# The second residual add moves to TensorE, and its product runs one slot later, with its followers

## What was changed

The identity matrix times `xf` is accumulated into the bank of `w2a` ahead of the product, so the bank holds the sum. The add on VectorE goes, the statistics and the third norm read the bank itself, and the bank is held until the norm is done. In the plan `w2a` and `w2b` go from slots 9 and 10 of TensorE to 10 and 11, `c2_zstats` from 12 to 13, `c2_rs` from 12 to 14, `c2_n3` from 14 to the end of 15, and `c2_gb` from 14 to 15. The last step and the tail are put in another order, and the tail's banks are chosen anew. The tail's own halves (chunks 6 and 7) keep their add on VectorE. In the diff the list of semaphores, which loses `c2_z2`, and the same wait in a function of the tail (`t_xf`) are left out.

```diff
@@ -222,9 +222,9 @@
                 ["mask_1"],
                 ["wx", "mask_2"],
                 ["a_tr"],
+                [],
                 ["w2a"],
-                ["w2b"],
-                ["ld", "c1_tr"],
+                ["ld", "w2b", "c1_tr"],
                 ["mix"],
                 ["skip"],
                 ["c2_o1", "w1_0"],
@@ -245,8 +245,8 @@
                 ["c1_xf"],
                 ["c1_xfT", "dt_act"],
                 ["c2_xm"],
-                ["c2_n3"],
-                ["c2_tanh", "w1_0"],
+                [],
+                ["c2_tanh", "w1_0", "c2_n3"],
             ],
             "dve": [
                 [],
@@ -261,8 +261,8 @@
                 ["c1_xstats"],
                 [],
                 [],
+                [],
                 ["c2_zstats"],
-                [],
                 [],
                 [],
             ],
@@ -279,10 +279,10 @@
                 ["c1_xrs"],
                 ["S"],
                 [],
+                [],
+                ["dx"],
                 ["c2_rs"],
-                ["dx"],
                 ["c2_gb"],
-                [],
             ],
             "sync": [
                 [],
@@ -316,45 +316,45 @@
 
         LAST = {
             "pe": ["mix@5", "w1_2@4", "c2_o1@5 c2_ohT@4", "c1_wout@6", "mask_0@4 c2_score@5", "mask_1@4 mask_2@4", "w1_0@5",
-                   "w1_1@5 c2_ohT@5", "w1_2@5", "w2a@4", "w2b@4", "c1_tr@6 mask_0@5", "mask_1@5 mask_2@5", "skip@7", "",
+                   "w1_1@5 c2_ohT@5", "w1_2@5", "mask_0@5", "mask_1@5 mask_2@5", "c1_tr@6 w2a@4", "w2b@4", "skip@7", "",
                    ""],
             "act": ["w1_1@4", "c2_xm@5 c1_xs@6", "w1_2@4", "c2_ohT@4 c2_n4@3 c2_tanh@5", "", "mask_0@4", "mask_1@4 mask_2@4",
-                    "c1_n@6 w1_0@5", "w1_1@5 c2_ohT@5", "w1_2@5", "", "c1_xf@6", "c1_xfT@6 mask_0@5",
-                    "mask_1@5 mask_2@5 c2_n3@4", "", ""],
+                    "c1_n@6 w1_0@5", "w1_1@5 c2_ohT@5", "w1_2@5", "mask_0@5", "c1_xf@6 mask_1@5 mask_2@5", "c1_xfT@6",
+                    "", "c2_n3@4", ""],
             "dve": ["", "c2_gstats@3 c2_oh@4", "gate@6", "", "", "c1_rr@6", "c2_oh@5", "", "", "c1_xstats@6", "", "",
-                    "c2_zstats@4", "", "", ""],
+                    "", "c2_zstats@4", "", ""],
             "pool": ["", "c2_grs@3", "", "", "c2_out@3", "c1_rs@6 hm_0@4", "hm_1@4", "c1_x1@6", "hm_2@4", "c1_xrs@6", "", "",
-                     "c2_rs@4 hm_0@5", "", "", ""],
+                     "hm_0@5", "c2_rs@4", "", ""],
             "sync": ["", "c_load3@7", "", "c_load4@7", "c2_out@3", "c_load5@7", "", "c_load6@7", "", "c_load7@7", "", "",
                      "", "", "", ""],
         }
 
         TAIL = {
-            "pe": """y14 y15 mix:0 wout:0 wout:1 o1:0 w01:0 score:0 w22:0 w2a@5 w2b@5 ohT:0 m01:0 m2:0 tr:0 w2:0 mix:1
-                tr:1 o1:1 w01:1 score:1 mix:2 mix:3 ohT:1 w22:1 m01:1 m2:1 o1:2 o1:3 score:2 score:3
+            "pe": """y14 y15 mix:0 wout:0 wout:1 w2a@5 w2b@5 o1:0 w01:0 w22:0 score:0 tr:0 ohT:0 mix:1 m2:0 m01:0 tr:1
+                w01:1 w22:1 o1:1 w2:0 score:1 mix:2 mix:3 ohT:1 o1:2 o1:3 m2:1 m01:1 score:2 score:3
                 w2:1 ohT:2 w22:2 w22:3 m2:2 m01:2 ohT:3 w01:2 w01:3 m2:3 m01:3 w2:2 w2:3""".split(),
-            "act": """xm:0 c2_n4@4 tanh:0 h01:0 n1:0 n1:1 h2:0 ohTc:0 xf:0 xfT:0 xf:1 xm:1 xfT:1 tanh:1 c2_n3@5 h01:1 xm:2
-                ohTc:1 h2:1 xm:3 tanh:2 tanh:3 c2_n4@5 n3:0 ohTc:2 h2:2 h2:3 ohTc:3 h01:2 h01:3 n3:1
+            "act": """c2_n4@4 xm:0 n1:0 n1:1 tanh:0 h01:0 xf:0 h2:0 xfT:0 xf:1 ohTc:0 xm:1 c2_n3@5 tanh:1 h01:1 xfT:1 h2:1
+                xm:2 n3:0 xm:3 ohTc:1 tanh:2 tanh:3 c2_n4@5 ohTc:2 h2:2 h2:3 ohTc:3 h01:2 h01:3 n3:1
                 n4:0 n4:1 n3:2 n3:3 n4:2 n4:3""".split(),
-            "dve": """c2_gb@4 c2_gstats@4 gate:0 gate:1 rr:0 rr:1 oh:0 x1:0 x1:1 hm01:0 hm2:0 c2_zstats@5 oh:1 c2_gb@5
-                c2_gstats@5 z:0 hm2:1 hm01:1 oh:2 oh:3 z:1 hm2:2 g:0 hm2:3 hm01:2 hm01:3 g:1 z:2 z:3
+            "dve": """c2_gb@4 c2_gstats@4 gate:0 gate:1 rr:0 rr:1 x1:0 x1:1 oh:0 c2_zstats@5 hm2:0 hm01:0 c2_gb@5 z:0 oh:1
+                c2_gstats@5 hm2:1 hm01:1 oh:2 oh:3 z:1 hm2:2 g:0 hm2:3 hm01:2 hm01:3 g:1 z:2 z:3
                 out:0 out:1 g:2 g:3 out:2 out:3""".split(),
-            "pool": """hm_1@5 hm_2@5 c2_grs@4 c2_out@4 r1:0 r1:1 r2:0 r2:1 c2_rs@5 c2_grs@5 r3:0 c2_out@5 r3:1 r4:0 r4:1
+            "pool": """hm_1@5 c2_grs@4 hm_2@5 c2_out@4 r1:0 r1:1 r2:0 r2:1 c2_rs@5 r3:0 c2_grs@5 c2_out@5 r3:1 r4:0 r4:1
                 r3:2 r3:3 r4:2 r4:3""".split(),
             "sync": "c2_out@4 c2_out@5 store:0 store:1 store:2 store:3".split(),
         }
         TAIL_BANK = {
-            "mix": (0, 2, 3, 2),
-            "wout": (1, 0),
-            "o1": (2, 2, 5, 2),
-            "w01": (3, 0, 5, 0),
-            "score": (1, 2, 3, 1),
-            "w22": (2, 3, 3, 1),
+            "mix": (0, 2, 2, 1),
+            "wout": (1, 2),
+            "o1": (1, 3, 2, 1),
+            "w01": (2, 2, 5, 0),
+            "w22": (3, 1, 3, 0),
+            "score": (1, 0, 2, 0),
+            "tr": (2, 4),
             "ohT": (1, 0, 2, 3),
-            "m01": (1, 0, 4, 2),
-            "m2": (2, 4, 2, 1),
-            "tr": (3, 0),
-            "w2": (1, 0, 0, 1),
+            "m2": (1, 0, 2, 1),
+            "m01": (3, 3, 4, 2),
+            "w2": (5, 1, 0, 1),
         }
         LATE = [(CHUNKS - 1, 0), (CHUNKS - 1, 1)]
         PAIRS = [(CHUNKS - 2, 0), (CHUNKS - 2, 1), (CHUNKS - 1, 0), (CHUNKS - 1, 1)]
@@ -729,13 +729,13 @@
             def c1_xf(n, par):
                 wait(act, "c1_xrs", n)
                 wait(act, "c1_tr", n - 1)
-                wait(act, "c2_z2", n - 3)
+                wait(act, "c2_w2", n - 3)
                 norm(xf[:, n % 3], x1[:, n % 4], 2, "c1_xf")
 
             def c2_n3(n, par):
                 wait(act, "c2_rs", n)
                 wait(act, "c2_gb", n - 1, 1)
-                norm(n3, z2, 3, "c2_n3")
+                norm(n3, tok("w2a"), 3, "c2_n3")
 
             def c2_n4(n, par):
                 wait(act, "c2_grs", n)
@@ -1086,11 +1086,8 @@
 
             def c2_zstats(n, par):
                 wait(dve, "c2_w2", n)
-                wait(dve, "c2_n3", n - 1)
-                nc.vector.tensor_tensor(z2[:, :, :], tok("w2a"), xf[:, n % 3], ALU.add).then_inc(s["c2_z2"], 1)
-                wait(dve, "c2_z2", n)
                 wait(dve, "c2_rs", n - 1)
-                stats(n, z2, 3, "c2_stats", "c2_mv")
+                stats(n, tok("w2a"), 3, "c2_stats", "c2_mv")
 
             def c2_gstats(n, par):
                 wait(dve, "c2_gb", n)
@@ -1445,11 +1442,13 @@
                 def piece_(n, par):
                     if part == 0:
                         wait(pe, "c2_hm", n)
-                        take("w2a", "c2_z2", n)
+                        take("w2a", "c2_n3", n)
+                        nc.tensor.matmul(W["w2a"][:, :], ident[:, :], xf[:, n % 3, :, :].rearrange("p i d -> p (i d)"),
+                                         start=True, stop=False)
                     for t in (0, 1) if part == 0 else (2, 3):
                         for j in range(GROUPS):
                             last = nc.tensor.matmul(tok("w2a")[:, t, :], hm[:, j, t * 128:(t + 1) * 128], w2[:, j, :],
-                                                    start=(j == 0), stop=(j == GROUPS - 1))
+                                                    start=False, stop=(t == NT - 1 and j == GROUPS - 1))
                     last.then_inc(s["c2_w2"], 1)
                 return piece_
```

More of the change, by code:

```diff
@@ L180, in build @@
             c2_mix c2_xm c2_o1 c2_tanh c2_score c2_oh c2_ohT_mm c2_ohT c2_w1 c2_h c2_mask c2_msb c2_hm
-            c2_w2 c2_z2 c2_stats c2_mv c2_rs c2_n3 c2_gb c2_gstats c2_gmv c2_grs c2_n4 c2_out
+            c2_w2 c2_stats c2_mv c2_rs c2_n3 c2_gb c2_gstats c2_gmv c2_grs c2_n4 c2_out
             t_gate t_wout t_rr t_r1 t_n1 t_x1 t_r2 t_xf t_tr t_xfT t_mix t_xm t_o1 t_tanh t_score t_oh t_ohT t_ohTc
```

## The program it belongs to

```python
def attn(x):                                   # state-space layer, d_inner 256, 16 states
    xn = x * rsqrt(mean(x*x) + 1e-6) * g
    x_s, z = split(xn @ W_in.T)
    xc = silu(causal_conv4(x_s) + conv_b)
    B, C, log_dt = split(xc @ W_x.T)           # 16, 16, 1
    dt = softplus(log_dt @ W_dt.T + b_dt)
    h[t] = exp(dt * A) * h[t-1] + dt * B * xc  # per channel and state
    y = (sum_s h * C + xc * D) * silu(z)
    return x + y @ W_out.T

def ffn(x):                                    # 9 paths of width 32, one is chosen per token
    xm = mix3(x)                               # over the neighbours in time
    h = xm @ W1[p] + b1[p];  paths = h @ W2[p] + b2[p]
    scores = tanh(xm @ Wo1 + bo1) @ Wo2 + bo2
    return LN_affine(x + paths[argmax(scores)], gamma, beta)

x = x + LN(attn(LN(x)))
x = x + LN(ffn(LN(x)))
```

## Baseline

| | us |
|---|---|
| median of 3 runs (lowest, highest) | 579.89 (579.4, 581.43) |
| profiled execution, its own time | 579.15 |
| its span | 577.4 |
| VectorE busy in the span | 546.2 (95%) |
| TensorE busy | 498.6 (86%) |
| GpSimd busy | 470.0 (81%) |
| ScalarE busy | 375.4 (65%) |
| identity product of a residual with a bank (L1375), each | 0.592 |

### Profiler output for the unedited kernel

How to read it: one execution, slowest core, us unless ns; L and a number is a source line. 1 busy time by engine, 2 the same in 40 slices (tenths; PEclk the granted TensorE clock), 3 DMA queues, 4 the chain that set the end, 5 groups by cost and what they waited for, 6 DMA issues and landing times.

```text
span 577.4 us, 6481 instructions
## 1 busy us (share of the span) xinstructions
PE 498.6 (86%) x1555; PEld 240.2 (42%) x1555; DVE 546.2 (95%) x1004; ACT 375.4 (65%) x663; POOL 470.0 (81%) x446
## 2 busy tenths in 40 slices
PE   4889679867887999889997999989997999888892
PEld 3334224323343445354443545354444544344661
DVE  6599999999999999989999999999999999999686
ACT  2977763778458655947677846957676756561573
POOL 6187886798689968799898999899898997978543
PEclk9989999999999999979999999989997999799997
DMA  4251231123212322122221131212222222100001
GB/s 98 56 188 53 99 119 70 42 75 110 74 73 75 105 78 67 43 73 76 74 92 56 59 111 49 84 67 91 74 91 75 64 97 68 65 1 0 20 18 38
DMA packets 27589, 41.43 MB, mean 72 GB/s; under 512 B 5718, under 2 KB 19232, under 8 KB 27552
## 3 DMA queue, kind: packets, MB, share of 16 engines
q1 hardware_dynamic: 26752, 40.75, 21.5%
q10 hardware_dynamic: 800, 0.27, 0.2%
HBM read 38.65 MB, written 2.36 MB: 71 GB/s over the span
## 4 chain that ended last, share of the span: by engine, by line
PE 38%; DVE 20%; issue 17%; ACT 14%; POOL 8%; DMA 1%; DVEq 0%; ACTq 0%; POOLq 0%
PE y_ps L1470 14%; DVE h L1120 11%; PE w_ps L1337 7%; ACT decay L854 5%; DVE bu_ps L1112 4%; POOL prod L654 3%; PE w_ps L1402 2%; PE w_ps L1423 2%; PE w_ps L1451 2%; PE b_ps L1461 2%; POOL hm L641 2%; PE y_ps L1395 1%; DVE st L1026 1%; ACT L854 1%; PE w_ps L1379 1%
## 5 line engine op out<-in xcount | busy, mean ns | idle before, releaser
L654 POOL TENSOR_TENSOR prod<-h,csb 128x1024 f32<-128x1024 f32 x128 | 301.6, 2358 | 45.0 <-issue 29.3
L1470 PE MATMUL y_ps<-prod,ident 128*128 128x512 f32 x512 | 248.4, 611 | 2.1 <-DVE yg L1057 1.1
L854 ACT ACTIVATE decay<-dt,nega 128x512 f32<-128x512 f32 x256 | 168.1, 715 | 9.1 <-DVE h L1120 8.8
L1470 PEld LDWEIGHTS y_ps<-prod,ident 128*128 128x128 f32 x512 | 100.6, 197 | 90.2 <-issue 82.5
L1112 DVE TENSOR_TENSOR bu_ps<-b_ps,dx 128x512 f32<-128x512 f32 x128 | 86.5, 676 | 2.7 <-PE b_ps L1461 2.1
L1112 DVE TENSOR_TENSOR b_ps<-b_ps,dx 128x512 f32<-128x512 f32 x128 | 88.0, 688 | 0.3 <-POOL dx L598 0.3
L1120 DVE TENSOR_TENSOR_SCAN h<-decay,carry,bu_ps 128x512 f32<-128x512 f32 x64 | 81.3, 1271 | 0.0
L1120 DVE TENSOR_TENSOR_SCAN h<-decay,carry,b_ps 128x512 f32<-128x512 f32 x64 | 80.3, 1254 | 0.0
L1120 DVE TENSOR_TENSOR_SCAN h<-decay,bu_ps 128x512 f32<-128x512 f32 x64 | 77.4, 1210 | 0.1
L1461 PE MATMUL b_ps<-S,sel 99*128 99x512 bf16 x126 | 50.1, 398 | 30.6 <-DVE h L1120 29.0
L1120 DVE TENSOR_TENSOR_SCAN h<-decay,b_ps 128x512 f32<-128x512 f32 x64 | 76.4, 1194 | 0.0
(11 more groups left out here) (222 smaller groups left out, 672.2 us busy)
## 6 DMA issues: line engine op xcount, KB each, us to landing
csb<-c_rows SPq DMA_DIRECT2D x64, 512.0 KB, 3.6
xa<-in_L_attn_x_dram SPq DMA_DIRECT2D x8, 256.0 KB, 5.0
xres<-in_L_attn_x_dram SPq DMA_DIRECT2D x8, 256.0 KB, 4.7
out_dram<-ob SPq DMA_DIRECT2D x6, 256.0 KB, 2.5
out_dram<-ob SPq DMA_DIRECT2D x4, 128.0 KB, 1.8
win_n<-in_L_attn_W_in_dram ACTq DMA_DIRECT2D x1, 256.0 KB, 4.2
c_rows<-coef SPq DMA_DIRECT2D x8, 32.0 KB, 1.6
w<-in_L_ffn_W_dram SPq DMA_DIRECT2D x3, 48.0 KB
```

The costliest lines, as they stand in the source:

```text
L654: last = nc.gpsimd.tensor_tensor(prod[:, u % RING, :, :], h[:, u % RING, :, :], cbc, ALU.mult)
L854: nc.scalar.activation(decay[:, place, i, :], dt[:, par, i, :], ACT.Exp, scale=nega[:, i, u:u + 1]).then_inc(s["decay_ready"], 1)
L1470: last = nc.tensor.matmul(y_ps[i][:, :], ident[:, :], prod[:, u % RING, i, :], start=(u == 0), stop=(u == NS - 1))
```

## On the chip

Slower: a run takes 1.1% more time than it did.

The changed kernel takes 585.60 us (median of 6 runs, 583.59 to 588.0) against 579.64 us before, a ratio of 1.0107 with a 95% interval of 1.0071 to 1.0142. It is slower by 6 us, outside the range of 575.0 to 581.3.

A forecast was written before the change was run, and what follows sets the result against it. VectorE was taken to bound the steps. From 579.9 us, the four steps add 0.1 (saving turned into a wait for GpSimd's shift), chunk 4 and the tail take off 1.4: 578.5 us, rounded, range 575.0 to 581.3.

The forecast's parts named there:

- VectorE bounds the steps: In the four rearranged steps VectorE was taken to set the time, busy 63.42 us of 65.
- The add and the wait for the second half go, 1.5 to 1.6 us a period: VectorE's 0.69 us add and its wait of up to 0.90 us go: 1.6 us in the second period, 1.5 in the fourth.
- TensorE takes 0.59 us more but is not waited for, and works where it had stalled: One 0.59 us identity product per chunk on TensorE, busy 60.59 of 65 us, would fill its stall on the last masked rows.
- The add itself is a gain of 0.7 us a chunk: Moving the residual add to TensorE would save VectorE 0.69 us in each of the four steps.
- The scale and shift, one product later on GpSimd, turn the saving into a wait of 2.4 and 1.6 us: GpSimd's shift comes 2.35 us later; VectorE waits 2.4 us in the second period, whose step lengthens 0.8, the fourth 0.1.
- Chunk 4 and the tail give 1.4 us: In the tail, chunk 4, with scale and shift on VectorE, gives -0.7 us, and chunk 5 in new order an estimated -0.7.
- The strongest way to be slower, a third norm that comes too late for GpSimd, at 582.5 us: Norm late in ScalarE's slot 15: GpSimd, then VectorE, waits some 1 us more per period, 582.5 us; slower had chance 0.15.

## Afterwards

### Why the prediction was wrong

The main cause of the loss is the order on TensorE in one slot. The second half of the product with the masked rows, which VectorE's statistics need, was put behind the small product `ld`, which waits for GpSimd's split coefficients S. TensorE stood idle there for 2.5, 1.1, 1.3 and 0.9 us in the four steps, with the half ready to run behind the wait. The half, and the spreads of B after it, came late to VectorE. With the half put ahead of that wait and nothing else changed the kernel took 581.8 us instead of 585.6 (ratios to before 1.0037 and 1.0107, intervals apart), and VectorE's waits for the half and for the next spread were gone in all four steps.

In what follows a period is one of the four steps in which the moved pieces run for chunks 0 to 3.

- **VectorE bounds the steps.** Right: it kept 95% of the span before, and each wait it got lengthened a step.
- **The add and the wait for the second half go, 1.5 to 1.6 us a period.** The add went. The wait did not: it fell from 0.90 only to 0.62 us in the second period, and was 1.46 in the last step, where there had been none. The statistics moved one slot later, but so did the product, which by itself brings the half no nearer. Only three of the four periods had such a wait to lose.
- **TensorE takes 0.59 us more but is not waited for, and works where it had stalled.** This is the step that failed. VectorE had waited for TensorE before, 0.90 us for the second half in the prediction's own rows. The term was also too small: 0.59 us is one of the two instructions that the trace shows for an identity product, and the whole took 1.02 to 1.32 us. The prediction took TensorE's busy time of 60.6 us in 65 for slack, and the end of one stall for a gain. The stall of 3.4 us in front of the masked rows became a wait of 2.35 us for VectorE and 1.11 us for S, and all the moved work then stood behind them. VectorE's waits for spreads from 200 to 500 us came to 4.5 us in 8 places, against 1.6 in 2. Moving the slots with every add left on VectorE took 584.5 us (1.0106, the whole loss).
- **The add itself is a gain of 0.7 us a chunk.** Not so as TensorE's queue stood. With the residual of four chunks alone moved to TensorE, in the old slots, the kernel took 581.8 us against 579.2: its identity product ran behind the wait for the masked rows, partly at the lower clock, and VectorE waited 1.8 to 3.0 us for the next spread. Issued ahead of that wait it cut those waits to at most 0.8 us and left the stretches that the change touches 2.6 us shorter than before, though the time, 581.0 us (ratio 0.9997 to 1.0041), shows no gain.
- **The scale and shift, one product later on GpSimd, turn the saving into a wait of 2.4 and 1.6 us.** The mechanism is right, the size was hidden: the waits were 1.05 us each, as VectorE came late from its waits for TensorE. With the half ahead of the wait for S they were 2.08 and 1.78 us, near the sum, and the four periods, from slot 9 of a step to slot 2 of the next, were -0.90, +0.57, -0.12 and +0.10 us against before, where the prediction had -0.95, +0.8, +0.15 and +0.1. Its arithmetic of the steps thus held once TensorE was in time. Moving the inverse root, the third norm and the scale and shift alone took 581.1 us, 1.9 more than before, though its trace shows only 0.3 us of that in the steps. Putting them back in the changed kernel gave nothing (586.6 us): VectorE then waited for TensorE instead, up to 1.99 us.
- **Chunk 4 and the tail give 1.4 us.** Wrong. The last step got 0.85 us longer (25.16 against 24.31), as its second half also came late. The tail showed no gain: with the old tail's order in the changed kernel the time was 586.2 us, and where the clock held, a tail of the old order took 51.9 us and one of the new 52.1.
- **The strongest way to be slower, a third norm that comes too late for GpSimd, at 582.5 us.** In part. GpSimd waited 2.16 us for the norm in the first period and 0.48 in the third, not some 1 us in each, and VectorE waited 1.07 and 1.01 us behind it. It followed from TensorE's order: with the half put ahead of the wait for S, GpSimd waited for no norm. ScalarE has a piece ahead of the norm for which it waits for TensorE, 2.92 us in the first period and 2.14 after that exchange.

What stays open is some 2 us of the 6. The parts that the change touches explain 3.85: the four periods and the end of the last step. The ten traces go by the clock in mid tail, ahead of TensorE's last matmul: five with none of it at the lower level took 51.9 to 52.7 us, one with about 3.4 us at it 53.4, four with about 6.8 us 55.3 to 55.6. Short and long ones occur with both tail orders. What decides it was not tested, and the medians cannot be split in this way, as each kernel has one trace.

### What to carry to other kernels

In an engine with a fixed order, the place of a piece relative to each wait counts for more than its slot: issue work whose inputs are ready ahead of an instruction that waits, not behind it, as one exchange was worth some 4 us here. A busy share below 100% is not slack where the engine's idle time lies in waits that the moved work ends up behind; add up its queue from the last point where it caught up to the piece that the bottleneck needs. When one wait is removed, look which wait stands next: here the shift, the spreads and the second half took turns.

### What was not expected of the hardware

A wait of TensorE can cost twice. With the add alone moved, after an idle time of 3.4 us, its clock went to the lower level, and the first half of the product took 2.77 us instead of 1.50, the identity product 2.08 for its two parts instead of 1.02. The length of the wait alone does not tell: in the kernel before the first half took 2.93 us behind a wait of 3.26 us and 1.72 behind one of 3.40, and with the identity product issued ahead of the wait it took 2.42 us behind 2.53 us and 1.60 behind 2.45. The Trainium skill (TensorE: Matmul & The Clock Gate, Part 1: The HAM clock gate) says that the half rate is the default state and that activity releases it, with no step between the two. These traces agree: behind its last work in the kernel before TensorE's clock was 0.50 from 571 us to the end, and there is no step between, as matmul lengths double, or nearly, and stretches of 1 us show 0.50 or 1.00 except where the clock changes. A mean of 5 us such as 0.62 has both levels in it.

The same instructions run at either level from one kernel to the next: the changed kernel's tail had the clock at 0.62 and 0.70 from 550 to 560 us, and the kernel that differs from it by the one exchange had 1.00, with the tail 3.2 us shorter. The slow tail was at the lower level for about 6.8 us while TensorE was 4.80 to 5.00 us busy of 5. A difference of 3 us between single traces can be this alone.
